# Sixty-four block rows written out on TensorE, and probabilities transposed as two row tiles in two banks

## The chip, the cores and the metric

The kernel runs on one core of a Trainium2 chip. The metric is the device time of one execution in microseconds, the median of several runs. Its engines work on their own instruction streams and meet at semaphores: TensorE (PE; its weight loads are shown apart, as PEld), VectorE (DVE), ScalarE (ACT), GpSimd (POOL) and SyncE (SP), which here issues the DMAs.

## The reference, cut to what matters

One layer over x (8 images of 256 channels, 64 x 64 pixels, float32): local attention with a halo, then a recurrence over the tokens, both with a residual.

```python
q = einsum('bchw,oc->bohw', x, wq)            # 8 heads of 32; blocks of 8 x 8 queries
k, v = windows of 14 x 14 around each block   # 196 keys
attn = einsum('bnqd,bnkd->bnqk', q * SCALE, k) + _pos_bias(q, height_rel, width_rel)
attn = softmax(where(mask, min, attn), axis=-1)
out = einsum('bnqk,bnkd->bnqd', attn, v)
x = x + (w_out @ out + b_out)                 # on the layer norm of x
# then, on the layer norm of the tokens, step by step:
i, o = sigmoid(x_t @ U + h @ V + b); g = tanh(...)
c = h * c + i * g; h = o * tanh(c)            # result: tokens + h
```

## The kernel before, in words

The attention stage goes over 64 block rows (8 images, 8 rows of blocks each). A block row has 8 blocks of 64 queries; it is worked in 8 units (`UNITS`), each of two neighbouring blocks (a duo) and four heads. All values are float32.

For a unit, `scores` (line 555) multiplies queries by keys: 64 x 64 tiles of the array, two heads and two blocks at a time, into two banks of PSUM. The two blocks lie in the partitions 0 to 63 and 64 to 127. VectorE takes the largest score (976), ScalarE the exponentials with their sums (840, four heads), VectorE the reciprocal of the sums (982), and GpSimd divides (1198): `probs` holds, for 128 queries (two blocks) and four heads, 196 probabilities. `turn_probs` (line 565) transposes them for the product with the values: for each half of the keys (`kh`, 98 keys) and each head a transpose of 128 queries by 98 keys, eight in all, half 0 into bank `PT_BANK`, half 1 into the bank behind it. ScalarE copies the first bank to `p_t` (847), VectorE the second (987). `weigh_values` (583) multiplies values by them, in 32 columns of the array for each head.

TensorE's order is written out by hand in `first_part` and `last_part`. In unit u's turn it does: `turn_probs` of unit u - 2 (the last two of a block row come in the next one's first turns); a piece of other work; `scores` of unit u; `weigh_values` of unit u - 2. The other work is, by turn: 0 the spreading of a norm (446) and the first half of `relate` (531, 535); 1 a mean (434) and keys (485); 2 keys (485) and values (506); 3 a mean (434) and values (506); 4 the second half of `relate` (531, 535); 5 variances (439) and the output's first half (485); 6 the queries (485); 7 the spreading of a norm (446) and the output's second half (485). So each piece follows a group of transposes. These pieces belong to neighbouring block rows.

`chain_rows` writes out the first four block rows and half of the fifth, loops over pairs of block rows (28 passes; the loop's end lies behind the queries of turn 6, ahead of its scores) and writes out the end. In the loop the semaphore values that are waited for are computed in registers. The other engines go over the block rows with `all_rows`, a loop of their own.

Two ways of waiting appear. `wait_ge` and `await_` put the wait on the next instruction where they can. `wait_alone` and `await_alone` give the wait an instruction of its own, an increment of the semaphore `passed` (lines 227, 228). `scores` has one such wait in every turn, for the exponentials of the unit before, and four in turn 0.

The recurrence stage behind it (lines 744, 753 and others) takes the rest of the time.

Of the kernel before, what the change touches and what calls it, by code (L numbers as in the profile page):

```python
# [27 lines left out]
ACT = mybir.ActivationFunctionType  # L28
# [3 lines left out]
P = 128  # L32
# [5 lines left out]
HPG = HEADS // G  # L38
# [3 lines left out]
ROWS = B * NB  # L42
Q = BLK * BLK
KEYS = WIN * WIN
KH = KEYS // 2
# [6 lines left out]
BUFS = 4  # L52
UNITS = NB // 2 * G
# [22 lines left out]
def metaformer(nc, x, wq, wk, wv, wo, b_out, rel_y, rel_x, U, V, bias, ident_d, mean_d, onehot_d, mask_d, out):  # L76
    ctx = ExitStack()
    with ctx:
# [3 lines left out]
        def sem(name):  # L82
            return ctx.enter_context(nc.semaphore(name))
# [12 lines left out]
        def carve(*shape):  # L96
            n = 1
            for s in shape:
                n *= s
            v = arena[:, at[0]:at[0] + n]  # L100
            at[0] += n
            assert at[0] <= arena.shape[1], at[0]
            if len(shape) == 1:
                return v
            names = "abcde"[:len(shape)]
            return v.rearrange(f"p ({' '.join(names)}) -> p {' '.join(names)}", **dict(zip(names, shape)))
# [18 lines left out]
        ident = carve(P)  # L125
# [3 lines left out]
        k_st = carve(G, BAND)  # L129
        v_st = carve(TILES, C)  # L130
        probs = [carve(HPG, KEYS) for _ in range(BUFS)]
        p_t = [carve(2, HPG, P) for _ in range(2)]
        o_b = [carve(G, BAND) for _ in range(2)]
        tn_b = carve(G, BAND)
        xs = carve(BAND)
# [24 lines left out]
        ps = ctx.enter_context(nc.psum_tensor("ps", [P, 8, 512], F32))  # L160
        S_BANK, PT_BANK, O_BANK, STAT_BANK = 0, 2, 4, 5
# [22 lines left out]
        rc_ready, pn_ready = sem("rc_ready"), sem("pn_ready")  # L184
        pt_ready, pt0_evac, pt1_evac = sem("pt_ready"), sem("pt0_evac"), sem("pt1_evac")
# [20 lines left out]
        def count(n, per, more=0):  # L206

            return n[0] * (2 * per) + (n[1] * per + more)

        def par_count(n, per):  # L210

            return n[0] * per + ((n[1] // 2 + 1) * per)
# [4 lines left out]
        def await_(eng, s, value, last=None):  # L217

            if isinstance(value, int):
                value = value if last is None else min(value, last)  # L220
                if value <= 0:
                    return
            eng.wait_ge(s, value)

        def wait_alone(eng, s, value):

            eng.wait_ge(s, value)
            eng.sem_inc(passed, 1)

        def await_alone(eng, s, value, last=None):  # L230
            if isinstance(value, int):
                value = value if last is None else min(value, last)
                if value <= 0:
                    return
            wait_alone(eng, s, value)
# [193 lines left out]
        def _(pe):  # L429
# [128 lines left out]
                last.then_inc(s_ready, 1)  # L558

            def turn_probs(n, u):  # L560
                pe.wait_ge(pn_ready, count(n, UNITS, u + 1))
                for kh in range(2):
                    await_(pe, (pt0_evac, pt1_evac)[kh], count(n, UNITS, u))
                    for s in range(HPG):
                        last = nc.tensor.transpose(ps[0:KH, PT_BANK + kh, P * s:P * s + P],  # L565
                                                   probs[u % BUFS][:, s, KH * kh:KH * kh + KH], ident)
                    last.then_inc(pt_ready, 1)

            def weigh_values(n, u):

                duo, g = divmod(u, G)
                if u == 0:
                    pe.wait_ge(v_loaded[n[1] % 2], par_count(n, 16 * 2 * NB))
                pe.wait_ge(pt0_evac, count(n, UNITS, u + 1))
                pe.wait_ge(pt1_evac, count(n, UNITS, u + 1))
                if g == 0:
                    await_(pe, o_evac, count(n, DUOS, duo))
                for kh in range(2):
                    for par in range(2):
                        for j in range(HPG):  # L580
                            slot, h = 2 * (j % 2) + j // 2, HPG * g + j
                            lo = P * g + Q * par
                            last = mm(ps[D * j:D * j + D, O_BANK, lo:lo + Q],  # L583
                                      v_t[n[1] % 2][0:KH, 2 * duo + par, kh, D * h:D * h + D],
                                      p_t[u % 2][0:KH, kh, slot, Q * par:Q * par + Q],
                                      start=(kh == 0 and par == 0), stop=(kh == 1 and par == 1), skip_group_check=True)
                last.then_inc(o_ready, 1)

# [23 lines left out]
            def first_part(n):  # L612

                before, past, late = row(n, -1), row(n, -2), row(n, -3)
                after, ahead, far = row(n, 1), row(n, 2), row(n, 3)
                turn_next(n, 0)
                if exists(late):
                    spread2(late)
                if exists(after):
                    relate(after, 0)  # L620
                scores(n, 0)
                weigh_next(n, 0)

                turn_next(n, 1)
                if exists(far):
                    mean1(far)
                if exists(ahead):
                    keys(ahead, 0)
                scores(n, 1)
                weigh_next(n, 1)  # L630

                turn_next(n, 2)
                if exists(ahead):
                    keys(ahead, 1)
                    values(ahead, 0)
                scores(n, 2)
                weigh_next(n, 2)

                turn_next(n, 3)
                if exists(past):  # L640
                    mean2(past)
                if exists(ahead):
                    values(ahead, 1)
                scores(n, 3)
                weigh_next(n, 3)

                turn_next(n, 4)
                if exists(after):
                    relate(after, 1)
                scores(n, 4)  # L650
                weigh_next(n, 4)

                turn_next(n, 5)
                if exists(far):
                    var1(far)
                if exists(past):
                    var2(past)
                if exists(before):
                    output(before, 0)
                scores(n, 5)  # L660
                weigh_next(n, 5)

                turn_next(n, 6)
                if exists(ahead):
                    queries(ahead, 0)
                    queries(ahead, 1)
            def last_part(n):
                before, far = row(n, -1), row(n, 3)
                scores(n, 6)
                weigh_next(n, 6)  # L670

                turn_next(n, 7)
                if exists(far):
                    spread1(far)
                if exists(before):
                    output(before, 1)
                scores(n, 7)
                weigh_next(n, 7)
# [11 lines left out]
                for m in range(G):  # L690
                    queries(n, m)

            def chain_rows():

                for n in range(4):
                    first_part((0, n))
                    last_part((0, n))
                first_part((0, 4))
                with pe.Fori(2, ROWS // 2 - 2) as half:
                    for n in range(2):  # L700
                        last_part((half, n))
                        first_part((half, n + 1))
                for n in range(3):
                    last_part((ROWS // 2 - 2, n))
                    first_part((ROWS // 2 - 2, n + 1))
                last_part((ROWS // 2 - 2, 3))

            pe.wait_ge(proj_consts, 16 * 5)
            normalise((0, 0))
            project_row((0, 0))  # L710
# [5 lines left out]
            project_row((0, 1))  # L716
            normalise((0, 2))
            pe.wait_ge(q_evac, 4)
            chain_rows()
            end, past, late = (0, ROWS - 1), (0, ROWS - 2), (0, ROWS - 3)  # L720
            turn_probs(end, UNITS - 2)
            spread2(late)
# [74 lines left out]
        def _(act):  # L797
            copy = nc.scalar.activation
# [45 lines left out]
            def keep_turned(n, u):  # L844
                await_(act, o_ready, count(n, UNITS, u - 1))
                act.wait_ge(pt_ready, count(n, 2 * UNITS, 2 * u + 1))
                copy(p_t[u % 2][0:KH, 0].rearrange("p l q -> p (l q)"), ps[0:KH, PT_BANK, :], ACT.Copy).then_inc(pt0_evac, 1)  # L847

            def step(n):
                before, after, ahead = row(n, -1), row(n, 1), row(n, 2)  # L850
# [67 lines left out]
        def _(dve):  # L918
            tt, ts, stt, cp = (nc.vector.tensor_tensor, nc.vector.tensor_scalar, nc.vector.scalar_tensor_tensor,
                               nc.vector.tensor_copy)  # L920
# [63 lines left out]
            def keep_turned(n, u):  # L984
                await_(dve, o_ready, count(n, UNITS, u - 1))
                dve.wait_ge(pt_ready, count(n, 2 * UNITS, 2 * u + 2))
                cp(p_t[u % 2][0:KH, 1].rearrange("p l q -> p (l q)"), ps[0:KH, PT_BANK + 1, :]).then_inc(pt1_evac, 1)  # L987

            def keep_result(n, duo):
                await_(dve, y_ready, count(n, 2, -2))  # L990
# [399 lines left out]
```

## Time and profile before

| what | value |
|---|---|
| median of 3 runs | 4453.27 us (4451.56 to 4456.46) |
| the profiled execution | 4451.26 us, its span 4449.4 us |
| busy over the span | PE 4294.2, PEld 3383.8, DVE 2377.9, ACT 2666.7, POOL 1806.7 us |
| attention stage | from about 97 to 2785 us |
| recurrence stage | from about 2825 to 4444 us |

In the rows below L565 is line 565 of the kernel before. A busy share of TensorE counts a matmul until its modelled end, and matmuls overlap; how far one group's start lies from the next one's is the better measure of what it takes. Of a float32 matmul that is not a transpose, the chip runs two instructions (eight multiplications of line 555 show as x16); a transpose is one. "issue" is time in which an engine waited for nothing that the profile shows.

### The profile page before, as it was taken

The page shows a single profiled execution, that of the slowest core. Times are in us where ns is not written, and L with a number is a line of the kernel's source. Part 1 is how long each engine was busy: PE and PEld are TensorE (multiplying, and loading weights), DVE is VectorE, ACT ScalarE, POOL GpSimd, SP SyncE. Part 2 cuts the span into 40 slices and gives each one's busy share as a digit, 9 for nine tenths or more (in the row PEclk, how much of TensorE's full clock was granted, in tenths as well). Part 3 has the DMA queues.
Part 4 walks back from the last instruction along what each step waited for, and adds up shares of the span by engine and source line. Part 5 has one row for each costly group of instructions (what it writes and reads, how often), then busy time and mean ns, then how long its engine had stood idle before and what let it go on. Part 6 is the DMA issues. An engine that isn't in the chain of part 4 may idle for free.

```text
span 4449.4 us, 138639 instructions
## 1 busy us (share of the span) xinstructions
PE 4294.2 (97%) x52160; PEld 3383.8 (76%) x52160; DVE 2377.9 (53%) x4046; ACT 2666.7 (60%) x7799; POOL 1806.7 (41%) x1173
## 2 busy tenths in 40 slices
PE   5999999999999999999999998799999999999998
PEld 3676666676666666766666666699999999999997
DVE  1666666666666666666666666233333333333333
ACT  2777677676776777767767676244444444444443
POOL 2455555555555545555555554101222222222221
PEclk8999999999999999999999999899999999999999
DMA  3455555555555555555555554401022021021100
GB/s 121 131 137 140 132 139 137 131 142 133 133 138 135 138 136 134 143 130 137 135 136 137 134 132 121 142 33 76 0 113 90 24 113 75 38 113 61 52 38 38
DMA packets 737432, 486.09 MB, mean 109 GB/s; under 512 B 548859, under 2 KB 683003, under 8 KB 733309
## 3 DMA queue, kind: packets, MB, share of 16 engines
q1 hardware_dynamic: 737020, 479.59, 38.4%
q8 instruction: 383, 6.28, 0.6%
q14 instruction: 29, 0.23, 0.0%
HBM read 310.92 MB, written 168.57 MB: 108 GB/s over the span
## 4 chain that ended last, share of the span: by engine, by line
PE 95%; issue 2%; POOL 1%; DVE 1%; ACT 1%; POOLq 0%; ACTq 0%; DVEq 0%
PE ps L753 18%; PE ps L744 18%; PE ps L485 15%; PE ps L565 11%; PE ps L555 9%; PE ps L583 6%; PE ps L506 5%; PE ps L531 3%; PE ps L535 3%; PE ps L434 2%; PE ps L439 2%; PE ps L446 1%; ACT arena L840 0%; POOL arena L1198 0%; DVE arena L976 0%
## 5 line engine op out<-in xcount | busy, mean ns | idle before, releaser
L840 ACT ACTIVATE arena<-ps,arena 128x196 f32<-128x196 f32 x2048 | 840.3, 422 | 774.6 <-PE ps L565 585.4
L1198 POOL TENSOR_TENSOR arena<-arena 128x784 f32<-128x784 f32 x512 | 764.2, 1493 | 1254.7 <-DVE arena L982 1251.7
L901 ACT ACTIVATE arena<-ps,gate_bias 128x128 f32<-128x128 f32 x1824 | 569.1, 363 | 850.3 <-PE ps L753 850.3
L753 PEld LDWEIGHTS ps<-arena 128*128 128x128 f32 x7296 | 862.3, 192 | 18.1 <-DVE arena L1099 1.8
L753 PE MATMUL ps<-arena 128*128 128x128 f32 x7296 | 863.8, 275 | 1.9 <-DVE arena L1099 1.6
L744 PE MATMUL ps<-arena 128*128 128x256 f32 x3648 | 840.1, 380 | 13.1 <-issue 13.1
L976 DVE TENSOR_REDUCE arena<-ps 128x4 f32<-128x784 f32 x512 | 499.0, 975 | 485.7 <-PE ps L555 480.6
L744 PEld LDWEIGHTS ps<-arena 128*128 128x128 f32 x3648 | 671.7, 191 | 92.6 <-issue 13.5
L485 PE MATMUL ps<-arena 128*128 128x512 f32 x1536 | 725.4, 602 | 6.4 <-DVE arena L950 2.8
L830 ACT ACTIVATE arena<-arena 32x512 f32<-32x512 f32 x512 | 582.5, 1138 | 9.6
L1091 DVE TENSOR_TENSOR arena<-arena 128x256 f32<-128x256 f32 x304 | 129.3, 425 | 838.0 <-ACT arena L901 838.0
L565 PE MATMUL ps<-arena 128*98 128x128 f32 x4096 | 555.1, 279 | 5.0 <-POOL arena L1198 5.0
L1257 POOL TENSOR_TENSOR arena<-arena 128x1024 f32<-128x1024 f32 x64 | 189.6, 2963 | 874.6 <-DVE arena L1099 874.6
L555 PE MATMUL ps<-arena 64*64 64x196 f32 x8192 | 458.1, 338 | 55.1 <-issue 39.5
L555 PEld LDWEIGHTS ps<-arena 64*64 64x64 f32 x8192 | 266.8, 132 | 314.2 <-issue 295.9
L485 PEld LDWEIGHTS ps<-arena 128*128 128x128 f32 x1536 | 273.9, 192 | 256.0 <-issue 247.7
L565 PEld LDWEIGHTS ps<-arena 128*98 128x98 f32 x4096 | 426.3, 128 | 53.3 <-POOL arena L1198 7.4
L840 ACT ACTIVATION_READ_ACCUMULATOR arena<-ps,arena 128x1 f32 x2048 | 416.8, 204 | 0.0
L987 DVE COPY arena<-ps 98x512 f32<-98x512 f32 x512 | 352.9, 689 | 107.8 <-PE ps L565 103.8
L967 DVE TENSOR_TENSOR arena<-ps,arena 32x512 f32<-32x512 f32 x512 | 352.0, 687 | 77.8 <-PE ps L535 63.7
L583 PEld LDWEIGHTS ps<-arena 98*32 98x32 f32 x16384 | 252.6, 109 | 148.3 <-issue 146.7
L583 PE MATMUL ps<-arena 98*32 98x64 f32 x16384 | 335.3, 222 | 1.3 <-ACT arena L847 1.3
(58 smaller groups left out, 4238.9 us busy)
## 6 DMA issues: line engine op xcount, KB each, us to landing
arena<-v_scratch SPq DMA_DIRECT2D x1024, 98.0 KB
arena<-in_x SPq DMA_DIRECT2D x128, 512.0 KB, 4.1
arena<-k_scratch SPq DMA_DIRECT2D x256, 225.5 KB, 3.8
arena<-tn_scratch SPq DMA_DIRECT2D x9, 4096.0 KB, 21.4
k_scratch<-arena SPq DMA_DIRECT2D x64, 512.0 KB, 3.8
v_scratch<-arena SPq DMA_DIRECT2D x64, 512.0 KB, 5.0
t_scratch<-arena SPq DMA_DIRECT2D x256, 128.0 KB, 4.2
tn_scratch<-arena SPq DMA_DIRECT2D x256, 128.0 KB, 3.4
```

The costliest lines, as they stand in the source:

```text
L485: last = mm(ps[:, bank, :], w[:, kt, m * P:(m + 1) * P], rhs(kt), start=(kt == 0), stop=(kt == G - 1))
L555: last = mm(ps[Q * par:Q * par + Q, S_BANK + hl, 256 * a:256 * a + KEYS], q_a[n[1] % 2][dims, pair, i, Q * hl:Q * hl + Q], keys_of(k_line[ ...
L565: last = nc.tensor.transpose(ps[0:KH, PT_BANK + kh, P * s:P * s + P], probs[u % BUFS][:, s, KH * kh:KH * kh + KH], ident)
L583: last = mm(ps[D * j:D * j + D, O_BANK, lo:lo + Q], v_t[n[1] % 2][0:KH, 2 * duo + par, kh, D * h:D * h + D], p_t[u % 2][0:KH, kh, slot, Q ...
L744: mm(dst[:, m], w_u[:, k, kt, P * m:P * m + P], src[:, kt], start=(m == 0 and kt == 0), stop=False, skip_group_check=True)
L753: last = mm(ps[:, 3 * (r // 2 % 2) + k, lo:lo + COLS], w_h[:, k, kt, P * m:P * m + P], prev[:, kt, :], start=False, stop=(m == G - 1 and k ...
L830: copy(dst.rearrange("p (x o) q -> p o x q", o=2), q_b[n[1] % 2][lo:lo + D, g, :].rearrange("p (o q x) -> p o x q", q=Q, o=2), ACT.Copy)\
L840: last = copy(probs[u % BUFS][:, s, :], ps[:, S_BANK + s // 2, 256 * (s % 2):256 * (s % 2) + KEYS], ACT.Exp, bias=nmx[u % BUFS][:, s:s + 1 ...
L901: last = nc.scalar.activation(gate[k][:, COLS * m:COLS * m + COLS], ps[:, 3 * (r // 2 % 2) + k, COLS * (G * (r % 2) + m):COLS * (G * (r % ...
L976: nc.vector.tensor_reduce(nmx[u % BUFS], s, AX_X, ALU.max, negate=True).then_inc(mx_ready, 1)
L987: cp(p_t[u % 2][0:KH, 1].rearrange("p l q -> p (l q)"), ps[0:KH, PT_BANK + 1, :]).then_inc(pt1_evac, 1)
L1198: nc.gpsimd.tensor_tensor(probs[u % BUFS], probs[u % BUFS], rc[u % BUFS].unsqueeze(2).to_broadcast([P, HPG, KEYS]), ALU.mult)\
```

## The change

It does three things. `chain_rows` and its loop go: TensorE's 64 block rows are written out one behind the other, with constants in the waits; the other engines keep their loops. `turn_probs` makes sixteen transposes instead of eight: for each key half and head one of the queries 0 to 63 and one of the queries 64 to 127 (`par`), each 64 rows of the array by 98 columns with 64 moving columns, the one into bank `PT_BANK`, the other into the bank behind it; `p_t` is laid out to match, so that each copy still moves 98 x 512 values of one bank, now one block's instead of one key half's. And the waits of `turn_probs`, for the division and for both copies of the group before, stand ahead of the group, each with an instruction of its own; both halves are reported at the group's end.

```diff
--- before.py
+++ after.py
@@ -129,7 +129,7 @@
         k_st = carve(G, BAND)
         v_st = carve(TILES, C)
         probs = [carve(HPG, KEYS) for _ in range(BUFS)]
-        p_t = [carve(2, HPG, P) for _ in range(2)]
+        p_t = [carve(2, 2, HPG, Q) for _ in range(2)]
         o_b = [carve(G, BAND) for _ in range(2)]
         tn_b = carve(G, BAND)
         xs = carve(BAND)
@@ -558,13 +558,18 @@
                 last.then_inc(s_ready, 1)
 
             def turn_probs(n, u):
-                pe.wait_ge(pn_ready, count(n, UNITS, u + 1))
+                wait_alone(pe, pn_ready, count(n, UNITS, u + 1))
+                await_alone(pe, pt0_evac, count(n, UNITS, u))
+                await_alone(pe, pt1_evac, count(n, UNITS, u))
                 for kh in range(2):
-                    await_(pe, (pt0_evac, pt1_evac)[kh], count(n, UNITS, u))
                     for s in range(HPG):
-                        last = nc.tensor.transpose(ps[0:KH, PT_BANK + kh, P * s:P * s + P],
-                                                   probs[u % BUFS][:, s, KH * kh:KH * kh + KH], ident)
-                    last.then_inc(pt_ready, 1)
+                        for par in range(2):
+                            rows = slice(Q * par, Q * par + Q)
+                            lo = Q * (HPG * kh + s)
+                            last = nc.tensor.transpose(ps[0:KH, PT_BANK + par, lo:lo + Q],
+                                                       probs[u % BUFS][rows, s, KH * kh:KH * kh + KH], ident[rows, rows])
+                            if kh == 1 and s == HPG - 1:
+                                last.then_inc(pt_ready, 1)
 
             def weigh_values(n, u):
 
@@ -582,7 +587,7 @@
                             lo = P * g + Q * par
                             last = mm(ps[D * j:D * j + D, O_BANK, lo:lo + Q],
                                       v_t[n[1] % 2][0:KH, 2 * duo + par, kh, D * h:D * h + D],
-                                      p_t[u % 2][0:KH, kh, slot, Q * par:Q * par + Q],
+                                      p_t[u % 2][0:KH, par, kh, slot, :],
                                       start=(kh == 0 and par == 0), stop=(kh == 1 and par == 1), skip_group_check=True)
                 last.then_inc(o_ready, 1)
 
@@ -689,21 +694,6 @@
                     values(n, i)
                 for m in range(G):
                     queries(n, m)
-
-            def chain_rows():
-
-                for n in range(4):
-                    first_part((0, n))
-                    last_part((0, n))
-                first_part((0, 4))
-                with pe.Fori(2, ROWS // 2 - 2) as half:
-                    for n in range(2):
-                        last_part((half, n))
-                        first_part((half, n + 1))
-                for n in range(3):
-                    last_part((ROWS // 2 - 2, n))
-                    first_part((ROWS // 2 - 2, n + 1))
-                last_part((ROWS // 2 - 2, 3))
 
             pe.wait_ge(proj_consts, 16 * 5)
             normalise((0, 0))
@@ -716,7 +706,9 @@
             project_row((0, 1))
             normalise((0, 2))
             pe.wait_ge(q_evac, 4)
-            chain_rows()
+            for n in range(ROWS):
+                first_part((0, n))
+                last_part((0, n))
             end, past, late = (0, ROWS - 1), (0, ROWS - 2), (0, ROWS - 3)
             turn_probs(end, UNITS - 2)
             spread2(late)
@@ -844,7 +836,7 @@
             def keep_turned(n, u):
                 await_(act, o_ready, count(n, UNITS, u - 1))
                 act.wait_ge(pt_ready, count(n, 2 * UNITS, 2 * u + 1))
-                copy(p_t[u % 2][0:KH, 0].rearrange("p l q -> p (l q)"), ps[0:KH, PT_BANK, :], ACT.Copy).then_inc(pt0_evac, 1)
+                copy(p_t[u % 2][0:KH, 0].rearrange("p h l q -> p (h l q)"), ps[0:KH, PT_BANK, :], ACT.Copy).then_inc(pt0_evac, 1)
 
             def step(n):
                 before, after, ahead = row(n, -1), row(n, 1), row(n, 2)
@@ -984,7 +976,7 @@
             def keep_turned(n, u):
                 await_(dve, o_ready, count(n, UNITS, u - 1))
                 dve.wait_ge(pt_ready, count(n, 2 * UNITS, 2 * u + 2))
-                cp(p_t[u % 2][0:KH, 1].rearrange("p l q -> p (l q)"), ps[0:KH, PT_BANK + 1, :]).then_inc(pt1_evac, 1)
+                cp(p_t[u % 2][0:KH, 1].rearrange("p h l q -> p (h l q)"), ps[0:KH, PT_BANK + 1, :]).then_inc(pt1_evac, 1)
 
             def keep_result(n, duo):
                 await_(dve, y_ready, count(n, 2, -2))
```

The end of the loop on TensorE: in the program before, the queries of turn 6, the loop's jump and the scores of unit 6.

```order
L485 MATMUL ps<-arena 128x512 [waits r_evac]
L485 MATMUL ps<-arena 128x512
L223 REGISTER_ALU [waits v_evac]
L485 MATMUL ps<-arena 128x512 [waits t_ready]
L485 MATMUL ps<-arena 128x512
L699 REGISTER_ALU
L699 COMPARE_AND_BRANCH
L555 MATMUL ps<-arena 64x196 [waits p_ready]
```

The same place in the changed program.

```order
L485 MATMUL ps<-arena 128x512 [waits r_evac,v_evac]
L485 MATMUL ps<-arena 128x512
L485 MATMUL ps<-arena 128x512 [waits t_ready,v_evac]
L485 MATMUL ps<-arena 128x512
L555 MATMUL ps<-arena 64x196 [waits p_ready]
```

The jump and the register instructions are gone; the work stands in the same order.

TensorE in turn 5, before: scores, weighing (583), the transposes of unit 3 (565), the variances (439). `pn_ready` is GpSimd's division, `pt0_evac` and `pt1_evac` are the two copies.

```order
L555 MATMUL ps<-arena 64x196 [waits p_ready]
L555 MATMUL ps<-arena 64x196 x7
L583 MATMUL ps<-arena 32x64 [waits o_evac,pt1_evac,pt0_evac]
L583 MATMUL ps<-arena 32x64 x15
L565 MATMUL ps<-arena 98x128 [waits pt0_evac,pn_ready]
L565 MATMUL ps<-arena 98x128 x3
L565 MATMUL ps<-arena 98x128 [waits pt1_evac]
L565 MATMUL ps<-arena 98x128 x3
L439 MATMUL ps<-arena 128x1 [waits xc2_ready,sqs1_ready]
```

The same place in the changed program (588 is the weighing, 569 the transposes).

```order
L555 MATMUL ps<-arena 64x196 [waits p_ready]
L555 MATMUL ps<-arena 64x196 x7
L588 MATMUL ps<-arena 32x64 [waits o_evac,pt1_evac,pt0_evac]
L588 MATMUL ps<-arena 32x64 x15
L569 MATMUL ps<-arena 98x64 [waits pn_ready,pt0_evac,pt1_evac]
L569 MATMUL ps<-arena 98x64 x15
L439 MATMUL ps<-arena 128x1 [waits xc2_ready,sqs1_ready]
```

Eight transposes of 128 moving columns have become sixteen of 64, and the second copy's wait has moved from the middle to the start. What follows a group of transposes is the same as before in every turn.

## Rows read from the trace of the kernel before

**Rows 1.** The page: busy us (share of the span) and instructions.

```profile
PE 4294.2 (97%) x52160; PEld 3383.8 (76%) x52160; DVE 2377.9 (53%) x4046; ACT 2666.7 (60%) x7799; POOL 1806.7 (41%) x1173
```

**Rows 2.** Stretches: length us, each engine's busy us (instructions), clock, DMA, GB/s.

```profile
97.00:2785.00 2688.00, 2627.93 (x40820) 1836.27 (x40816) 1754.56 (x2787) 1902.56 (x5606) 1418.36 (x1002) 1.00 0.53 135
```

**Rows 3.** What TensorE waited for, looped part: us, times, longest us.

```profile
PE ps L555 <- issue: 39.1, 28, 1.9
```

**Rows 4.** Timeline, TensorE: start us, length us, line, operands, count [idle before].

```profile
1460.10 0.90 PE L555 MATMUL ps<-arena 64*64 64x196 f32 x16
...
1461.51 1.08 PE L565 MATMUL ps<-arena 128*98 128x128 f32 x8
1462.52 1.15 PE L531 MATMUL ps<-arena 128*64 128x64 f32 x32
1463.50 1.10 PE L535 MATMUL ps<-arena 128*64 128x64 f32 x32
...
1465.94 1.08 PE L565 MATMUL ps<-arena 128*98 128x128 f32 x8
1466.86 1.84 PE L439 MATMUL ps<-arena 128*128 128x1 f32 x16
...
1477.33 0.90 PE L555 MATMUL ps<-arena 64*64 64x196 f32 x16 [0.94 <-issue]
...
1483.31 1.08 PE L565 MATMUL ps<-arena 128*98 128x128 f32 x8
...
1485.74 1.10 PE L535 MATMUL ps<-arena 128*64 128x64 f32 x32
1486.95 0.56 PE L555 MATMUL ps<-arena 64*64 64x196 f32 x8
```

**Rows 5.** Timeline, weight loads, in short stretches, counts as far as each reaches.

```profile
1465.99 0.13 PEld L565 LDWEIGHTS ps<-arena 128*98 128x98 f32 x1
...
1464.53 0.15 PEld L555 LDWEIGHTS ps<-arena 64*64 64x64 f32 x4
...
1464.53 0.21 PEld L555 LDWEIGHTS ps<-arena 64*64 64x64 f32 x8
```

**Rows 6.** Timeline, TensorE: line 434 behind another tile shape and behind the same.

```profile
98.38 1.12 PE L434 MATMUL ps<-arena 128*128 128x512 f32 x2
...
1446.56 1.02 PE L434 MATMUL ps<-arena 128*128 128x512 f32 x2
```

**Rows 7.** A row written out: waits of TensorE's sequencer (ns; first, last start us), timeline.

```profile
L223 PEldq EVENT_SEMAPHORE  x1: 51/51/51, 253.6 to 253.6; - x1
...
254.07 1.08 PE L565 MATMUL ps<-arena 128*98 128x128 f32 x8
...
256.50 1.10 PE L535 MATMUL ps<-arena 128*64 128x64 f32 x32
257.54 0.73 PE L555 MATMUL ps<-arena 64*64 64x196 f32 x12
...
L228 PEldq EVENT_SEMAPHORE  x4: 51/51/51, 256.9 to 257.3; - x4
```

**Rows 8.** Timeline near the end, where TensorE waits: GpSimd, ScalarE, TensorE.

```profile
2759.37 1.49 POOL L1198 TENSOR_TENSOR arena<-arena 128x784 f32<-128x784 f32 x1 [1.12 <-DVE arena L982]
...
2762.39 0.43 ACT L840 ACTIVATE arena<-ps,arena 128x196 f32<-128x196 f32 x1
...
2760.91 1.08 PE L565 MATMUL ps<-arena 128*98 128x128 f32 x8 [0.21 <-POOL arena L1198]
...
2763.06 0.40 PE L555 MATMUL ps<-arena 64*64 64x196 f32 x4 [0.21 <-ACT arena L840]
```

**Rows 9.** Timeline, GpSimd: the divisions of units 2, 3 and 6.

```profile
1459.22 1.49 POOL L1198 TENSOR_TENSOR arena<-arena 128x784 f32<-128x784 f32 x1 [0.82 <-DVE arena L982]
...
1464.09 1.49 POOL L1198 TENSOR_TENSOR arena<-arena 128x784 f32<-128x784 f32 x1
...
1481.44 1.49 POOL L1198 TENSOR_TENSOR arena<-arena 128x784 f32<-128x784 f32 x1 [5.37 <-DVE arena L982]
```

## What the change does to the time: the prediction

> **What bounds the kernel now.** I read the page first: TensorE is busy 97% of the span [rows 1]. A busy share says little by itself, so the second look is at one stage: in the attention stage, 2688 us, TensorE is busy 2628 us at full granted clock, ScalarE 1903, VectorE 1755, GpSimd 1418, the DMA engines 0.53 [rows 2]. The third look is what TensorE waited for in the looped part: nothing but 28 waits of 39.1 us in sum, put down to "issue", all ahead of line 555 [rows 3]. The timeline shows where: behind the queries, before the scores of unit 6, where the loop jumps back (start 1477.33) [rows 4]. So the stage goes by TensorE's own sequence. The recurrence behind it is not touched by the change.
>
> The fourth look is the cost of one transposition group. It starts at 1465.94 and the next work at 1466.86: 0.92 us for eight transposes [rows 4]. Where lines 531/535 follow, which use half of the columns, it is 1.01 (1461.51 to 1462.52): a change of tile shape costs 0.09 to 0.10 more [rows 4]. The second load starts 0.05 behind the first (1465.94 to 1465.99) [rows 4, 5], so one transpose costs (0.92 - 0.05)/8 = 0.109 us, set by its 128 moving columns; the next loads are hidden.
>
> **Part 1, the loop.** The branch at the loop's end goes: 28 waits, 39.1 us [rows 3]. Besides, in the second half of each pass the scores of unit 0 start 1.21 us after line 535 (1485.74 to 1486.95), where without register work it is 1.04 (256.50 to 257.54, a row that is written out now) [rows 4, 7]: four waits with an instruction of their own each, 0.15 us apart (x4 from 256.9 to 257.3) [rows 7], no longer hidden once register instructions stand between them. 28 x 0.17 = 5. Together 44 us. Bounds: nothing, if straight code has to wait for its instructions as often as the jump does; 46, with the last matmul's tail that the idle figure leaves out. I take 44, because the rows written out at the start already run without such a wait [rows 7].
>
> **Part 2, the transposes.** Eight of 128 moving columns become sixteen of 64, in pairs on the upper and lower 64 rows of the array. No transpose of this form is in the trace. The nearest rows are lines 531/535, pairs of half-column tiles with 64 moving columns: 32 instructions, 16 pairs, take 0.98 us to the next line (1462.52 to 1463.50) [rows 4], less 0.045 for the first load, so 0.0585 per pair. That two row halves can load and run together is shown by line 555, whose four tiles are two row halves by two column halves: four loads within 0.15 us, hardly more than one alone (0.13), and eight within 0.21 [rows 5]. Hence a group is 0.05 + 8 x 0.0585 = 0.52. What the change adds is a change of tile shape behind the group: 0.095, and the first load of what follows is not hidden any more. Line 434 takes 1.12 us for two matmuls behind another shape and 1.02 behind the same [rows 6], so 0.10 for a full load; 0.05 for a transposed one.
>
> By what follows (the order shows it): lines 434, 439 or 485 in five units of eight: 0.52 + 0.095 + 0.10 = 0.715 for 0.92, gain 0.20 each; line 446 in two units: 0.665, gain 0.25 each; line 531 in one, where the shape changes already: 0.615 for 1.01, gain 0.395. A block row gains 1.0 + 0.5 + 0.395 = 1.89 us. Bounds of one transpose's step: 0.029 (pairs together) and 0.056 or a little more (each alone); I take 0.029, by line 555.
>
> One rule speaks against the change. The first two transposed loads start 0.05 us apart with 98 columns [rows 4, 5]. The Trainium skill (TensorE: Matmul & The Clock Gate, section "LDWEIGHTS (loading the stationary operand)") has a load's time as columns over 1.2 per ns, whatever the number of rows; sixteen loads of 98 columns in line would be 1.31 us by that estimate, and the whole 4.70 ms. The measured load is nearly half of that, so I keep the row; that loads of the two halves might stand in line is a rival below, at the row's price.
>
> **Part 3, the waits that the change adds.** A group now begins with three waits, each with an instruction of its own, where before they sat on the loads. What one such wait costs when it blocks: line 565, with its wait on the load, starts 0.05 behind GpSimd's end (2759.37 + 1.49 to 2760.91); line 555, behind a wait with its own instruction, 0.24 behind the last exponential (2762.39 + 0.43 to 2763.06) [rows 8]. Two more at 0.15 [rows 7] make a blocked group start 0.24 + 0.30 = 0.54 behind the division. Where nothing blocks, the three need 0.19 + 0.30 = 0.49, and TensorE's sequencer comes to this place 0.47 ahead of the first transpose (253.6 to 254.07, the one to a tenth only) [rows 7]: late by nothing to 0.1, and I take 0.045. What is queued behind: the whole group, the scores and everything else on TensorE. That both evacuations of the old group are now waited for at the start costs nothing: they end units earlier. That both halves are reported at the end costs nothing either, because ScalarE copies its half only behind the exponentials.
>
> Who is late? The division on GpSimd. Unit 3: its scores start at 1460.10, its division ends at 1464.09 + 1.49 = 1465.58, its group starts at 1465.94 [rows 4, 9], 5.84 behind the scores. With the gain between them (0.395 less 0.045) it could start at 5.49. But GpSimd works without a break from the division before (1459.22) to the end of this one [rows 9], tied to unit 2, whose distance shrinks by 0.155: its end moves to 5.48 + 0.155 = 5.64 behind the scores, and the group to 5.64 + 0.54 = 6.18. That is 0.69 us of a new wait. Unit 6: scores 1477.33, division ends at 1481.44 + 1.49 = 1482.93, 5.60 later; group at 1483.31, 5.98 later [rows 4, 9]; with 0.25 gained and 0.045 lost it could be 5.775, but 5.60 + 0.54 = 6.14: 0.365. In the other units the division ends earlier against its group (and unit 7 gets the time of unit 6's wait): 0.045 each, six times, 0.27. Sum of the waits 1.33 a block row; bounds 0 (all hidden) and 1.6.
>
> **The sum.** 64 block rows; the first and the last wait for chains of other engines anyway, so 62: 62 x (1.89 - 1.33) = 35. The profiled execution took 4451.26 us (span 4449.4 and 1.9 around it). 4451 - 44 - 35 = 4372; the median of the runs is 2 us above it: 4374.
>
> **The rivals.** (a) The waits are hidden: the sequencer runs further ahead than I read, or GpSimd's chain shifts with the rest. Then 62 x 1.89 = 117: 4453 - 44 - 117 = 4292. For it: before, no group in the loop waits for the division. Against: the distances of 0.36 and 0.38 in units 3 and 6. (b) Straight code does not save the stall, because instructions are fetched no faster: 4374 + 44 = 4418. Against: written-out rows now. This is also the case in which the change doesn't do what it says. (c) Loads of the two row halves stand in line, sixteen at 0.05 = 0.80 instead of 0.52: per row 5 x 0.08 + 2 x 0.03 - 0.11 = 0.35 lost and some 0.6 of waits, 62 x 0.95 = 59: 4453 - 44 + 59 = 4468. Against: line 555's eight loads within 0.21. (d) Slower, one mechanism: in the transposing form the two row halves do not run together, so that each transpose takes its own 64 columns, 0.0585. Place: every group; price: 0.05 + 16 x 0.0585 + 0.095 + 0.10 = 1.18 for 0.92, 0.26 five times, 0.21 twice, 0.07 once, 1.79 a row, and waits of about 0.45: 62 x 2.24 = 139, less 44: 4548. It decides from a mean step of about 0.043 us on, between 0.029 and 0.0585. For it: no transposing pair is in the trace, and a transposed load is of another kind (0.05 for 98 columns).
>
> **How the numbers follow.** Forecast with waits of this kind 0.52, (a) 0.17, (b) 0.06, (c) 0.09, (d) 0.09, and 0.07 for other faster mixtures of these. The range reaches from (a) to (b) with a margin, 4286 to 4425, which leaves out (c), (d) and a little more. Within 0.2% (9 us, about what a measurement of this kernel can tell from no change) hardly any case lies: 0.04, at the edge of (c). Slower: 0.15; faster: 0.81.
>
> **What would show it.** Right: no "issue" before line 555 in the middle of the stage; a group of sixteen taking about 0.6 us to the next line's start; first-step delays behind it; a wait for GpSimd's division at the groups of units 3 and 6, of 0.7 and 0.4 us, where there was none; block rows of about 41 us, all alike. Wrong: pairs starting 0.05 apart and not together (c, d); idle time before the group in units 0, 1, 4, 5 (the sequencer's lead is shorter than read); a new wait for ScalarE's or VectorE's copies ahead of the weighing.

## The result, and the profile after

The changed kernel takes 4416.58 us (median of 4 runs, 4405.52 to 4425.5) where the one before takes 4452.42: a ratio of 0.9919 with a 95% interval of 0.9898 to 0.9940. It is faster by 36 us, where 79 were forecast. The profiled execution took 4416.29 us.

The page of the kernel after, busy time by engine, answers to [rows 1]:

```profile
span 4414.4 us, 146761 instructions
PE 4242.5 (96%) x56256; PEld 3256.6 (74%) x56256; DVE 2367.9 (54%) x4046; ACT 2663.6 (60%) x7799; POOL 1806.2 (41%) x1173
```

The attention stage and its middle, as stretches with the columns of [rows 2]:

```profile
97.00:2751.00 2654.00, 2574.38 (x44934) 1708.51 (x44932) 1744.58 (x2787) 1897.46 (x5606) 1417.03 (x1002) 0.97 0.54 137
...
250.00:2600.00 2350.00, 2301.14 (x39993) 1525.77 (x39992) 1559.90 (x2484) 1688.77 (x4968) 1272.70 (x901) 0.97 0.55 139
```

The number to see is the third from the end: the granted clock is 0.97, where [rows 2] has 1.00. Every other column looks like a kernel that gained. In the kernel before, the trace's records of the granted clock show 3 stretches at half clock (1.2 of 2.4 GHz) between 250 and 2600 us, 10 us in sum; in the kernel after, 28 of them with 133 us. All 28 begin between 1.0 and 2.2 us behind the start of line 439, the sixteen one-column matmuls of turn 5.

Two of the three stretches of the kernel before stand at that same place, in its trace from the start (start, length, line, operands, count):

```profile
2444.27 1.84 PE L439 MATMUL ps<-arena 128*128 128x1 f32 x16
2445.97 3.63 PE L485 MATMUL ps<-arena 128*128 128x512 f32 x4
```

The granted clock there is 0.54 between 2446.0 and 2449.7 us, and line 485 takes 3.63 us where 1.96 is usual. So the clock fell at this place before the change, too, if only twice; a mean of 1.00 over the stage hid it.

What TensorE waited for between 138 and 2640 us (us in sum, times, longest), for [rows 3]:

```profile
PE ps L569 <- POOL arena L1190: 26.3, 49, 0.8
PE ps L569 <- issue: 19.7, 65, 0.8
```

The 39.1 us ahead of line 555 are gone. In their place stand the group's own waits, for the division (1190 now); the entries left out come to 7.8 us together.

A block row at full clock, from TensorE's timeline (start, length, line, operands, count, idle before), for [rows 4] and [rows 6]; 555 are scores, 588 the weighing, 569 the transposes:

```profile
466.17 0.89 PE L555 MATMUL ps<-arena 64*64 64x196 f32 x16
...
472.35 0.65 PE L569 MATMUL ps<-arena 64*98 64x64 f32 x16
472.93 1.98 PE L485 MATMUL ps<-arena 128*128 128x512 f32 x4
...
478.56 1.12 PE L434 MATMUL ps<-arena 128*128 128x512 f32 x2
...
482.75 0.65 PE L569 MATMUL ps<-arena 64*98 64x64 f32 x16
483.34 1.15 PE L531 MATMUL ps<-arena 128*64 128x64 f32 x32
...
486.18 0.65 PE L588 MATMUL ps<-arena 98*32 98x64 f32 x32
487.42 0.65 PE L569 MATMUL ps<-arena 64*98 64x64 f32 x16 [0.59 <-POOL arena L1190]
488.01 1.95 PE L439 MATMUL ps<-arena 128*128 128x1 f32 x16
489.81 1.96 PE L485 MATMUL ps<-arena 128*128 128x512 f32 x4
491.71 0.89 PE L555 MATMUL ps<-arena 64*64 64x196 f32 x16
...
502.45 0.65 PE L588 MATMUL ps<-arena 98*32 98x64 f32 x32
503.40 0.66 PE L569 MATMUL ps<-arena 64*98 64x64 f32 x16 [0.30 <-issue]
...
506.58 0.90 PE L555 MATMUL ps<-arena 64*64 64x196 f32 x16
```

A group takes 0.58 to 0.59 us to the next line (472.35 to 472.93, 482.75 to 483.34). The row lasts from 466.17 to 506.58, 40.4 us; in the kernel before, a row without the loop's end takes 41.53. GpSimd's divisions of units 3 and 6 in this row, for [rows 9]:

```profile
485.48 1.49 POOL L1190 TENSOR_TENSOR arena<-arena 128x784 f32<-128x784 f32 x1
...
501.46 1.49 POOL L1190 TENSOR_TENSOR arena<-arena 128x784 f32<-128x784 f32 x1 [4.13 <-DVE arena L974]
```

They end at 486.97 and 502.95, and the groups start 0.45 behind each (487.42, 503.40).

Now another row of the same kernel, its turn 5:

```profile
404.97 0.65 PE L569 MATMUL ps<-arena 64*98 64x64 f32 x16 [0.59 <-POOL arena L1190]
405.55 2.17 PE L439 MATMUL ps<-arena 128*128 128x1 f32 x16
407.58 3.42 PE L485 MATMUL ps<-arena 128*128 128x512 f32 x4
410.93 0.89 PE L555 MATMUL ps<-arena 64*64 64x196 f32 x16
```

and the same stretches with the granted clock (third from the end):

```profile
403.00:407.50 4.50, 3.91 (x80) 3.40 (x80) 3.21 (x5) 3.71 (x12) 1.97 (x3) 0.96 0.92 249
407.50:411.00 3.50, 3.50 (x10) 1.30 (x12) 1.65 (x4) 0.87 (x1) 3.50 (x4) 0.57 0.21 70
411.00:415.00 4.00, 4.00 (x70) 2.50 (x70) 2.83 (x5) 1.97 (x9) 0.72 (x1) 1.00 0.28 81
```

The wait of 0.59 is the same. But the four matmuls of line 485 take 3.42 us for 1.96: the clock fell to its lower level towards the end of the sixteen one-column matmuls (439) and rose again near the end of the output's half. TensorE counts as busy through all of it. From each start of line 439 to the next, between 200 and 2615 us, 28 of 58 rows take less than 41 us, 17 about 42.1 and 13 about 43.6: 1.7 or 3.2 us more, 17 x 1.7 + 13 x 3.2 = 71 us. The mean row is 41.64 us. Of these 30 long rows 29 have a stretch at half clock; the one without takes 41.57.

### The profile page after: what moved, and what is told of

Its sections match the earlier page's. It is cut to its first block, busy times and chain, and to the rows that moved or that the text cites. A ratio compares the mean times of both kernels' runs of the same rounds, so it can differ in the third digit from the quotient of the medians.

```text
span 4414.4 us, 146761 instructions
## 1 busy us (share of the span) xinstructions
PE 4242.5 (96%) x56256; PEld 3256.6 (74%) x56256; DVE 2367.9 (54%) x4046; ACT 2663.6 (60%) x7799; POOL 1806.2 (41%) x1173
## 4 chain that ended last, share of the span: by engine, by line
PE 66%; issue 16%; POOL 15%; ACT 2%; DVE 1%; POOLq 0%; ACTq 0%; DVEq 0%
PE ps L745 18%; PE ps L736 18%; PE ps L485 10%; POOL arena L1190 6%; PE ps L555 5%; PE ps L569 4%; PE ps L588 3%; POOL arena L1173 2%; PE ps L506 2%; PE ps L439 2%; ACT arena L832 2%; POOL arena L1176 2%; PE ps L434 1%; POOL arena L1164 1%; PE ps L531 1%
## 5 line engine op out<-in xcount | busy, mean ns | idle before, releaser
L485 PE MATMUL ps<-arena 128*128 128x512 f32 x1536 | 790.4, 647 | 6.3 <-DVE arena L942 2.8
L555 PE MATMUL ps<-arena 64*64 64x196 f32 x8192 | 470.1, 345 | 15.8 <-ACT arena L832 15.0
L569 PE MATMUL ps<-arena 64*98 64x64 f32 x8192 | 339.0, 222 | 56.0 <-POOL arena L1190 35.7
L979 DVE COPY arena<-ps 98x512 f32<-98x512 f32 x512 | 351.7, 687 | 46.2 <-PE ps L569 41.4
L569 PEld LDWEIGHTS ps<-arena 64*98 64x98 f32 x8192 | 269.7, 125 | 110.9 <-issue 76.1
```

Source lines behind the costliest of these rows:

```text
L485: last = mm(ps[:, bank, :], w[:, kt, m * P:(m + 1) * P], rhs(kt), start=(kt == 0), stop=(kt == G - 1))
L555: last = mm(ps[Q * par:Q * par + Q, S_BANK + hl, 256 * a:256 * a + KEYS], q_a[n[1] % 2][dims, pair, i, Q * hl:Q * hl + Q], keys_of(k_line[ ...
L569: last = nc.tensor.transpose(ps[0:KH, PT_BANK + par, lo:lo + Q], probs[u % BUFS][rows, s, KH * kh:KH * kh + KH], ident[rows, rows])
```

## The experiments

Times are compared by ratios, since the kernel before was run again beside each group (medians 4450.45, 4454.17, 4460.1). "Clean row" is a block row at full clock, "stretches" those at half clock between 250 and 2600 us; both come from the one profiled execution of each kernel.

| kernel | us | ratio (95%) | clean row | stretches |
|---|---|---|---|---|
| after | 4416.6 | 0.9919 (0.9898 to 0.9940) | 40.4 | 28, 133 us |
| e1_unroll | 4408.7 | 0.9910 (0.9893 to 0.9927) | 41.53 | 0 |
| e2_loop | 4534.0 | 1.0184 (1.0160 to 1.0209) | 40.4; 45 to 49 every second | 44, 188 us |
| e3_fold | 4370.2 | 0.9825 (0.9804 to 0.9846) | 39.75 | 40, 140 us |
| e4_wide | 4344.9 | 0.9775 (0.9750 to 0.9801) | 40.4 | 0 |
| e8_before_wide | 4402.2 | 0.9878 (0.9857 to 0.9898) | 41.53 | 0 |
| e9_old3 | 4389.1 | 0.9846 (0.9817 to 0.9875) | 40.6 | 16, 75 us |
| e10_new3 | 4412.4 | 0.9907 (0.9883 to 0.9931) | 41.3 | 12, 41 us |
| e5_fold_wide | 4360.7 | 0.9793 (0.9766 to 0.9819) | 39.75 | 7, 34 us |
| e12_fold_wide_early | 4357.4 | 0.9782 (0.9758 to 0.9806) | 39.59 | 9, 58 us |
| e14_old3_fold | 4347.7 | 0.9754 (0.9734 to 0.9774) | 40.0 | 17, 65 us |
| e13_sync | 4289.7 | 0.9626 (0.9607 to 0.9646) | 39.59 | 2, 10 us |

**e1_unroll: one part alone.** The kernel before, with TensorE's rows written out and nothing else.

```diff
-            chain_rows()
+            for n in range(ROWS):
+                first_part((0, n))
+                last_part((0, n))
```

> The kernel before with TensorE's 64 block rows written out, and nothing else changed. The changed kernel showed 37 stretches at half clock (177 us) in the attention stage, the kernel before a handful. Theory 'thin stretch' (the new blocked wait of turn 5 together with the sixteen one-column matmuls behind it lowers the clock) and theory 'form' (the transposes on half the rows lower it wherever they stand): no more than 5 stretches at half clock, the stalls at the loop's end gone, 4452 - 45 = 4407 us. Theory 'loop' (taking the loop away lowers the clock, by the even period of the block rows): tens of stretches and no gain, 4450 us or more.

It took 4408.7, 42 us less than the kernel before beside it. All TensorE waits between 338 and 2640 us:

```profile
PE ps L583 <- issue: 0.5, 1, 0.5
```

The loop's part of the forecast (44) holds, and straight code does not wait for its instructions. Set beside the kernel after, this says more: the intervals overlap, and e1's mean row of 41.55 us is no longer than the 41.64 of after. As far as these runs can tell, the whole gain comes from the loop; what the transposes won in a clean row was given back.

**e2_loop: the other part alone.** The kernel after, with `chain_rows` and its loop put back (the diff above, reversed).

> The changed kernel with TensorE's loop put back: the transposes as row tiles and the waits with instructions of their own alone. Block rows at full clock should take 40.4 us for 41.5, 62 x 1.1 = 68 us less than before. Theories 'thin stretch' and 'form': tens of stretches at half clock as in the changed kernel, 4452 - 68 + 80 = 4464 us, or down to 4430 if the stalls of the loop's end shift the rows out of step. Theory 'loop': a handful of stretches, 4384 us.

4534.0, slower than either expected. TensorE's timeline around a loop's end:

```profile
1087.58 3.70 PE L485 MATMUL ps<-arena 128*128 128x512 f32 x8
1092.91 0.89 PE L555 MATMUL ps<-arena 64*64 64x196 f32 x16 [1.63 <-issue]
1093.74 0.52 PE L588 MATMUL ps<-arena 98*32 98x64 f32 x19
1095.99 0.64 PE L588 MATMUL ps<-arena 98*32 98x64 f32 x13 [1.73 <-issue]
1096.56 1.09 PE L569 MATMUL ps<-arena 64*98 64x64 f32 x16
```

Behind the known stop at the jump stands a second one, of 1.73, in the middle of one unit's weighing, and behind it half clock (the group takes 1.09 for 0.65). Between 338 and 2740 us the waits ahead of lines 555 and 588 come to 91.6 us, where the kernel after has 1.5; and 55 us more at half clock are worth some 30, if 133 us cost 72 in the kernel after (e4 below). Together that is about the 117 us named next. The two parts are not additive: writing the rows out is worth 42 us with the old transposes and 4534 - 4417 = 117 with the new ones. That the second stop has to do with instructions not yet there is a guess; why this kernel has it and the kernel before, with the same loop, does not, is open.

**e3_fold: is it the length of the blocked wait?** The kernel after, with the waits on the transposes again.

```diff
-                wait_alone(pe, pn_ready, count(n, UNITS, u + 1))
-                await_alone(pe, pt0_evac, count(n, UNITS, u))
-                await_alone(pe, pt1_evac, count(n, UNITS, u))
+                await_(pe, pt0_evac, count(n, UNITS, u))
+                await_(pe, pt1_evac, count(n, UNITS, u))
+                pe.wait_ge(pn_ready, count(n, UNITS, u + 1))
```

> The changed kernel with the three waits ahead of a group of transposes put on the instructions again, all at the group's start. A blocked group should start 0.05 us behind the division instead of 0.45: the wait of unit 3 falls from 0.66 to 0.26 us, that of unit 6 from 0.37 to nothing, 62 x 0.77 = 48 us less. Theory 'thin stretch': with the shorter wait the stretches at half clock fall to less than half of 37, 4369 - 50 = 4320 us or less. Theory 'form': as many stretches as before, 4417 - 48 = 4369 us.

The waits of unit 3 shrink to this (138 to 2640 us), and those of unit 6 are gone:

```profile
PE ps L569 <- POOL arena L1190: 14.3, 57, 0.3
```

The clean row falls from 40.4 to 39.75, as the shorter waits should make it. But 38 of 56 rows take about 41.4, one stretch at half clock each, and there are more stretches than in after. All 40 begin 1.3 to 2.6 us behind the start of line 439. The wait's length is not what decides by itself.

**e4_wide: the clock alone.** The kernel after, with each one-column matmul of line 439 made 64 columns wide; VectorE reads every 64th. The sums are the same.

```diff
-    last = mm(ps[:, STAT_BANK, col + t:col + t + 1], ..., mean_w[:, 0:1], ...
+    last = mm(ps[:, STAT_BANK, Q * (col + t):Q * (col + t) + Q], ..., mean_w[:, 0:Q], ...
```

> The changed kernel with the one-column matmuls of the variances (line 439) made 64 columns wide; their time is set by the weight load (0.11 us each), so the instructions take no longer, and their blocked predecessor stays. Theory 'thin stretch': the stretches at half clock go to nearly none, 4417 - 82 = 4335 us. Theory 'form': they stay, 4417 us. If only the wait matters and not the columns behind it, also 4417 us.

Unit 3's turn in e4_wide:

```profile
481.75 0.65 PE L569 MATMUL ps<-arena 64*98 64x64 f32 x16 [0.59 <-POOL arena L1190]
482.33 2.00 PE L439 MATMUL ps<-arena 128*128 128x64 f32 x16
484.17 1.94 PE L485 MATMUL ps<-arena 128*128 128x512 f32 x4
```

The wait of 0.59 stands as before, the variances take 1.84 us to the next line (1.80 in after's clean row), and the clock does not fall between 250 and 2600 us: rows of about 40.4 (54 of 58), no stretch at half clock, 4344.9. So the fallen clock costs the changed kernel 4416.6 - 4344.9 = 72 us by the medians, 64 by the two ratios, each of which is known to some 10 us; the rows' lengths gave 71. The Trainium skill (TensorE: Matmul & The Clock Gate, section "Why this matters for your kernels") advises for thin-M matmuls (M under 512) to pad M or to do all K-tiles, the pieces of the contraction, ahead of the next DMA, as the clock otherwise swings with every K-tile. No run here does either: e4 widens the moving operand, at a place where TensorE waits on no DMA, and it is e4's own trace that shows the clock staying up.

**e8_before_wide: the control.** e1 with the same widening.

> The kernel before with rows written out and the variances' matmuls 64 columns wide, old transposes. The wider matmuls take no time of their own and the kernel with rows written out had no half clock in its middle, so nothing more than that one: 4408 us by every theory that puts the gain of the 64 columns down to the clock; 4390 us or less if they gain by something else.

Rows of 41.53, as in e1, and 0 stretches in both; the time is 6.5 us below e1's, with intervals that overlap. Where the clock stays up, the widening by itself gives at most that, against 72 us in the changed kernel.

**e9_old3 and e10_new3: which part of the group brings the clock down.** e9 is the kernel after with the old eight transposes in unit 3 alone (the group ahead of line 439) and the new waits; e10 is e1 with the sixteen row tiles in unit 3 alone, waits on the transposes, where nothing blocks.

```diff
+                if u == 3:
+                    # e9: eight transposes of 128 queries; e10: sixteen of 64
+                    ...
+                    return
```

> The changed kernel with the old transposes (eight of 128 queries) in unit 3 alone, the group that stands ahead of the one-column matmuls; its three waits and so its blocked wait of 0.66 us stay. Theory 'form in turn 5' (row tiles directly ahead of the one-column matmuls lower the clock): a handful of stretches at half clock, block rows of 40.6 us, 4417 - 82 + 14 = 4349 us. Theory 'blocked wait in turn 5': stretches as before, 37 or so, 4431 us.

> The kernel before with rows written out and the row tiles in unit 3 alone, waits on the instructions. The time from unit 3's scores to its group does not shrink, so there is no blocked wait. Theory 'form in turn 5': tens of stretches at half clock, 4408 - 14 + 80 = 4474 us. Theory 'blocked wait in turn 5': a handful, block rows of 41.3 us, 4394 us.

16 and 12 stretches: both lie between the theories, and neither stands alone. The row tiles in unit 3 go with more falls in both comparisons: 12 in e10 for none in e1, 28 in after for 16 in e9. They also shorten the row in both (41.53 to 41.3, 40.6 to 40.4), so that their form by itself is not shown to be the reason. What the blocked wait adds is not shown either, as e9 differs from e1 in the other seven groups and in the length of its row too.

**e5_fold_wide and e12_fold_wide_early: both cures.** e5 is e3 and e4 together; e12 puts, besides, TensorE's variances (line 439) ahead of unit 3's group in turn 5.

```diff
-                turn_next(n, 5)
                 if exists(far):
                     var1(far)
                 if exists(past):
                     var2(past)
+                turn_next(n, 5)
```

> The changed kernel with the waits put on the instructions and the variances' matmuls 64 columns wide. Both theories: a handful of stretches at half clock, block rows of 39.75 us instead of 40.4, 4345 - 40 = 4305 us. If the half clock comes back with the shorter block row as it did with the waits put on the instructions alone, 4370 us.

> As the kernel with the waits on the instructions and 64 columns, and in turn 5 the variances' matmuls stand ahead of unit 3's group, so that the last blocked wait (0.26 us a block row for GpSimd's division) is covered by them. Both theories: 62 x 0.26 = 16 us less than that kernel, 4290 us; no gain if the group, later by 1.8 us, makes VectorE's reciprocal of unit 4 late.

Both missed: the clean row is what was expected (39.75, 39.59), but many rows are longer. In e5, TensorE and, below it, SyncE's queue (start, length, line, operands, count):

```profile
1110.28 0.89 PE L555 MATMUL ps<-arena 64*64 64x196 f32 x16
1115.33 0.79 PE L588 MATMUL ps<-arena 98*32 98x64 f32 x32 [4.15 <-DMA arena<-v_scratch]
1116.04 1.09 PE L569 MATMUL ps<-arena 64*98 64x64 f32 x16
```

```profile
1203.85 1.46 SPq L269 DMA_DIRECT2D k_scratch<-arena  x1
1208.91 2.98 SPq L282 DMA_DIRECT2D arena<-k_scratch  x4
1212.14 0.41 SPq L273 DMA_DIRECT2D v_scratch<-arena  x1
1216.98 15.72 SPq L292 DMA_DIRECT2D arena<-v_scratch  x16
```

The sixteen value loads take 15.7 us to issue, and SyncE stands still twice until a store has landed: 1205.3 to 1208.9 and 1212.6 to 1217.0. These loads, the two stops of 3.6 and 4.4 us and the other issues fill nearly all of its 40.7 us from one store of the keys to the next (1203.85 to 1244.52). It has no slack left for a row of under 40 us, the values come late, TensorE stops for up to 4.2 us, and the clock falls behind that too. A new bound, hidden until the row was short enough; the next run tests it.

**e14_old3_fold and e13_sync: filling SyncE's gaps.** Two issues that do not depend on the stores move into the two gaps. e13 is e12 with this; e14 is e9 with this and e3's waits.

```diff
-                if exists(row(n, 4)):
-                    load_x(row(n, 4))
                 ...
                     store_keys(row(n, 2))
+                if exists(row(n, 4)):
+                    load_x(row(n, 4))
...
+                load_residual(n)
                 if exists(row(n, 1)):
                     load_values(row(n, 1))
-                load_residual(n)
```

> The changed kernel with the old transposes in unit 3, the waits on the instructions (so the blocked wait of turn 5 is 0.26 us), one-column variances as in the changed kernel, and SyncE's two loads moved. Block rows at full clock of 39.98 us. Theory 'both add up' (the row tiles ahead of the one-column matmuls and the long blocked wait each lower the clock): a handful of stretches at half clock, 4408 - 62 x 1.55 = 4312 us. Theory 'short rows' (one-column matmuls bring the half clock whenever the block rows are shorter than about 41 us, whatever stands ahead of them): tens of stretches, 4370 us.

> The kernel with waits on the instructions, 64 columns and the variances ahead of unit 3's group, and on SyncE two loads moved: the load of x stands between the keys' store and the keys' load, the residual's load between the values' store and the values' load, where SyncE sat idle 3.1 and 4.5 us for a store to land. Theory 'SyncE': the waits for the values' load and the irregular long block rows (up to 47 us) come from SyncE's queue, whose own work fills about 40 us of a block row; with the idle time used the rows are 39.6 us throughout, no stretches at half clock, 4345 - 62 x 0.82 = 4294 us. Theory 'DMA engines': the loads themselves are slow, no change, 4357 us.

e13 differs from e12 in the order of SyncE's issues alone. It took 4289.7, ratio 0.9626 (0.9607 to 0.9646), 68 us less than e12 and the fastest of all, with rows of 39.59 almost throughout. All that TensorE waited for between 250 and 2500 us:

```profile
PE ps L535 <- issue: 0.5, 2, 0.3
PE ps L439 <- issue: 0.5, 1, 0.5
PE ps L555 <- issue: 0.4, 2, 0.2
```

e14, with the thin matmuls, the old group ahead of them and short waits, still has 17 stretches, 16 of them behind line 439, and took 4347.7, between its two expectations. The division keeps its group of unit 3 waiting for 0.26 us in the mean (12.9 us in 50 waits). So the fall needs neither the row tiles in unit 3 nor a wait as long as 0.59 us; the two falls in the kernel before say the same.

## Why the prediction was right and wrong, step by step

- **The loop** (forecast 44): right. e1 measures 42, and the rival that straight code stalls (b) falls. That its 4418 us lies next to the 4416.6 measured is a coincidence.
- **A group's length** (forecast 0.52 and 0.095 for the change of shape, 0.615): right, measured 0.58 to 0.59 in both kinds of place. The two row halves do run together; (c) and (d) fall, by the group at 472.35. The Trainium skill (TensorEngine Tiling (Array Packing), section "Key Properties") has tiles load and multiply independently, and the trace agrees; the estimate of 1.31 us for sixteen loads in line does not hold here. (The load of 0.05 us was three fifths of that estimate's 0.082, not nearly half.)
- **The first load behind a group** (0.10): right, line 434 takes 1.12 for the 1.02 of [rows 6]. The gain before waits is 5 x 0.235 + 2 x 0.285 + 0.425 = 2.17 us a row, forecast 1.89.
- **The waits** (forecast 0.69 in unit 3, 0.365 in unit 6, 0.045 in the six others): right in place, a little too large. Unit 3 lost 0.66 (the weighing at 486.18 takes 0.58 to the next line, the group starts at 487.42), unit 6 0.37, the others nothing that the timeline shows. Sum 1.03, forecast 1.33. Rival (a), no waits, falls.
- **The clean row**: 41.53 - 40.4 = 1.13 us gained, forecast 0.56. By this and the loop, 4451 - 42 - 62 x 1.13 = 4339; e4, where the clock stays up, took 4345.
- **The step that failed** is the one on what bounds the kernel: "TensorE is busy 2628 us at full granted clock". The row was read rightly [rows 2], but the sum then took every duration at that clock and did not ask whether the changed sequence would keep it. It does not: 29 of 58 rows have a stretch at half clock around the one-column matmuls of line 439 and the output behind them. That costs 72 us, shown by e4: as much as the whole gain of the transposes, 62 x 1.13 = 70. No rival held it, and "block rows of about 41 us, all alike" was wrong in its last two words. The two falls at line 439 in the trace of the kernel before were the warning, and the stage's mean clock of 1.00 [rows 2] hid them.

So the time came out 43 us above the forecast: 72 for the clock, less some 35 by which the clean row was better (62 x 0.57), and a few us from the loop's 42 for 44 and the ends. That it still lies between 4286 and 4425 is luck: two errors of opposite sign met. The clean row gained twice what was forecast, because the groups gained more (2.17 for 1.89 us) and the waits cost less (1.03 for 1.33).

What stays open: why the clock falls in one row and not in the next. At this place it needs the thin matmuls (e4 against after). The new group ahead of them goes with more falls (e10 against e1, after against e9). The shorter wait did not make them fewer: 40 in e3 for 28 in after, 17 in e14 for 16 in e9, though e14's loads also stand in another order. A shorter row as such may count, too; no run separates that from the group's form.

## What to carry to other kernels

A change that shortens the work around a stretch of thin matmuls is to be priced at the clock that the new sequence will be granted: look for the stage's thinnest place, and read the granted clock of short windows there, not the busy share nor the stage's mean. A few falls there before the change are a warning. Widening the one-column matmuls to 64 columns cost 0.04 us a row here and was worth 72 us. And when the bounding engine's cycle shrinks, the next one (here the queue that issues the DMAs) has to be asked how long its own cycle is before the gain is booked.

## What was not expected of the hardware

TensorE shows as busy through the one-column matmuls, 16 in 1.8 us, and yet the granted clock fell there; with 64 columns they take 1.84 us and it did not. In e2, a second stop of 1.7 us stood some work behind the one at the loop's jump. And on SyncE sixteen value loads took 15.7 us to issue, 0.98 each, so that issues and two stops of 8.0 us for stores filled the queue's row of about 40 us (e5); putting two other issues into those stops brought 68 us (e13 against e12).
